# Expert stage of a graph and mixture-of-experts layer: the loop over pairs of token tiles written out on four engines

**Trace summary.** How to read it: one execution, slowest core, us unless ns; L and a number is a source line. 1 busy time by engine, 2 the same in 40 slices (tenths; PEclk the granted TensorE clock), 3 DMA queues, 4 the chain that set the end, 5 groups by cost and what they waited for, 6 DMA issues and landing times.

```text
span 1732.6 us, 34031 instructions
## 1 busy us (share of the span) xinstructions
PE 1530.2 (88%) x13070; PEld 682.4 (39%) x13072; DVE 1053.8 (61%) x2239; ACT 933.1 (54%) x1113; POOL 732.7 (42%) x414
## 2 busy tenths in 40 slices
PE   5588899999999999988899899999999999629896
PEld 2243343333434343323643233333333333517775
DVE  4367666666666666611534688788888864624543
ACT  2244688788888888777120255555555555112332
POOL 2000488878888888877283680000000000042323
PEclk9899999999999999999885699999999999559998
DMA  9934102021120202020382331101110110031110
GB/s 217 272 104 136 47 8 55 15 48 48 20 56 7 55 8 55 1 86 7 115 245 77 109 110 32 29 5 32 29 32 5 29 44 8 0 94 46 51 40 11
DMA packets 83576, 103.54 MB, mean 60 GB/s; under 512 B 50316, under 2 KB 61518, under 8 KB 82736
## 3 DMA queue, kind: packets, MB, share of 16 engines
q1 hardware_dynamic: 66112, 60.32, 13.5%
q0 software_dynamic: 10640, 34.53, 7.1%
q10 hardware_dynamic: 6688, 6.82, 1.2%
HBM read 74.78 MB, written 33.86 MB: 63 GB/s over the span
## 4 chain that ended last, share of the span: by engine, by line
PE 48%; POOL 30%; DVE 11%; issue 5%; DMA 3%; ACT 2%; SPq 0%; POOLq 0%; DVEq 0%; ACTq 0%
POOL arena L599 29%; PE ps L853 13%; PE ps L961 12%; PE ps L831 5%; DVE amax L1246 4%; PE ps L841 3%; ACT arena L740 2%; PE ps L1122 2%; PE ps L1033 2%; PE ps L1114 2%; DVE arena L1313 2%; PE ps L1116 1%; PE ps L1115 1%; PE ps L1124 1%; PE ps L1123 1%
## 5 line engine op out<-in xcount | busy, mean ns | idle before, releaser
L853 PE MATMUL ps<-arena 96*32 96x512 f16 (+3 forms) x7168 | 695.7, 391 | 39.3 <-DVE amax L1240 14.3
L740 ACT ACTIVATE arena<-ps 128x1024 f32<-128x1024 f32 x512 | 522.1, 1021 | 332.0 <-PE ps L853 326.4
L599 POOL TENSOR_TENSOR arena<-arena 128x1024 f32<-128x1024 f32 x224 | 527.7, 2356 | 261.9 <-ACT arena L740 232.0
L961 PE MATMUL ps<-arena 128*64 128x512 f32 (+1 forms) x2048 | 532.3, 598 | 10.1 <-ACT arena L740 9.9
L853 PEld LDWEIGHTS ps<-arena 96*32 96x32 f16 (+3 forms) x7168 | 276.8, 102 | 599.5 <-issue 222.0
L1240 DVE CUSTOM_DVE_ANT_0 arena<-ps,arena 128x512 bf16<-128x512 f32 x512 | 341.4, 691 | 94.3 <-PE ps L853 92.5
L1246 DVE TENSOR_REDUCE amax<-ps 128x1 f32<-128x512 f32 x512 | 331.4, 687 | 101.2 <-PE ps L853 99.2
L720 ACT ACTIVATE ps<-arena 128x1024 f32<-128x1024 uint8 x258 | 265.1, 1028 | 10.8 <-PE ps L903 2.7
L964 PE MATMUL ps<-arena,ones 128*32 128x512 f32 x1024 | 265.3, 596 | 0.0
L639 POOL DMA_INDIRECT sorted_tokens<-arena,slot_row x16 | 15.7, 978 | 491.5 <-DVE slot_row L1452 487.0
L961 PEld LDWEIGHTS ps<-arena 128*64 128x64 f32 (+1 forms) x2048 | 124.3, 123 | 113.2 <-ACT arena L740 40.7
(11 more groups left out here) (145 smaller groups left out, 1233.2 us busy)
## 6 DMA issues: line engine op xcount, KB each, us to landing
arena<-in_L_ffn_W POOLq DMA_DIRECT2D x32, 512.0 KB, 4.3
arena<-in_adj POOLq DMA_DIRECT2D x16, 512.0 KB, 20.4
arena<-gnn_q SPq DMA_DIRECT2D x21, 256.0 KB, 5.1
gnn_q<-arena SPq DMA_DIRECT2D x16, 256.0 KB, 6.8
gnn_k<-arena SPq DMA_DIRECT2D x16, 256.0 KB, 4.5
gnn_v<-arena ACTq DMA_DIRECT2D x16, 256.0 KB, 4.5
arena<-gnn_v SPq DMA_DIRECT2D x8, 512.0 KB, 6.1
arena<-gnn_k SPq DMA_DIRECT2D x7, 512.0 KB, 4.3
```

Source lines behind the costliest of these rows:

```text
L599: pool.tensor_tensor(total, first, A.p[:, n % RING, :], ALU.add).then_inc(A.s.summed, 1)
L740: nc.scalar.activation(A.p[:, n % RING, :].rearrange("p (a b) -> p a b", a=2), ps[:, slot:slot + 2, :], ACT.Exp, scale=A.scale).then_inc(A ...
L853: m = pe.matmul(bank[c:c + A.dim, :], weights[:, c:c + A.dim], moving, start=start, stop=stop, skip_group_check=onto)
L961: m = pe.matmul(acc[A.dim * half:A.dim * (half + 1), :], A.v[p][:, kt, :], pr, start=first_kt, stop=last_kt)
```

**Starting point.**

- median of 3 runs: 1732.29 us (1731.69 to 1733.29)
- the profiled execution: 1734.35 us, its span 1732.6 us
- expert tiles, first turned tile to the end: 1547.3 to 1732.6 us
- the ten passes of the loop: about 1558.8 to 1708.3 us
- two passes, 1603.10 to 1633.05 us: 29.95 us: PE busy 27.03, weight loads 21.87, DVE 14.88, ACT 8.71, POOL 9.34
- share of the chain that ended last, 1560 us on: lines 1114 to 1124 of PE 79.3%, its line 1087 4.0%, issue 9.1%
- instruction queues, whole span: q8: 94 packets, 1.54 MB; q14: 42 packets, 0.34 MB

**Computes.**

```python
x = x + gnn(layernorm(x), adj)
h = layernorm(n + attention(n))          # n = layernorm(x)
probs = softmax(h @ gate_W + gate_b)
idx, gw = argmax(probs), max(probs)
hid = gelu(h @ W1[idx] + b1[idx])        # 256 -> 1024
x = x + gw * (hid @ W2[idx] + b2[idx])   # 1024 -> 256
```

**Change tried.** On SP, ACT, PE and DVE the hardware loop becomes a loop of Python, so that ten copies of its body stand one after the other in the instruction stream and `i` is a constant in each. The register loads of the experts' numbers and the weight addresses that hang on them stay. POOL's part was straight code already.

```diff
-            with sp.Fori(0, TILE_PAIRS - 1) as i:
+            for i in range(TILE_PAIRS - 1):
                 for p in range(2):
                     sp.wait_ge(s_sT, i * 2 + (p + 1))
                     load_sorted(2 * i + (2 + p), p)
...
-            with act.Fori(0, TILE_PAIRS - 1) as i:
+            for i in range(TILE_PAIRS - 1):
                 for p in range(2):
                     gelus(p, 2 * i + (2 + p))
...
-            with pe.Fori(0, TILE_PAIRS - 1) as i:
+            for i in range(TILE_PAIRS - 1):
                 e = experts_of(2 * i, 4)
                 turn(1, 2 * i + 3)
                 hidden_and_out(0, 2 * i + 2, 2 * i, e[2], e[0])
                 turn(0, 2 * i + 4)
                 hidden_and_out(1, 2 * i + 3, 2 * i + 1, e[3], e[1])
...
-            with dve.Fori(0, TILE_PAIRS - 1) as i:
+            for i in range(TILE_PAIRS - 1):
                 e = experts_of(2 * i, 4)
                 for n, p in ((1, 1), (2, 0)):
```

**Effect.** About level: a run takes 0.4% less time than it did.

The median went from 1733.57 to 1727.16 us (8 runs of each kernel); the ratio is 0.996, its 95% interval 0.9947 to 0.9972. The profiled execution has a span of 1726.7 us in place of 1732.6, and its first turned tile starts at 1547.95 in place of 1547.31 us, so the expert tiles take 178.75 us in place of 185.29. In these two executions all of the gain lies there.

What follows compares the result with a forecast made beforehand. PE was taken to set the pace, busy 27.03 of 29.95 us in two passes. Branch 0.9 plus loop exit 0.4, about 1.3 us off 1732.29, with a small lean to the odd-pass term, gave 1730.7 us, between 1727.0 and 1733.2.

Steps and rivals of the forecast that it cites:

- the other engines' streams lie off the path: In the loop's passes: DVE and ACT have slack, so their shorter streams, and SP's, do not set the time.
- The branch: At the head of each pass on PE: its removal saves about 0.1 us, nine times, 0.9 us.
- Waits on register values: In mid-pass on PE: no gap of a size to matter, so constants there bring nothing visible.
- Leaving the loop: In PE's 1.19 us gap behind the loop: may be 0.4 us of it, which goes.
- The 0.7 us that odd passes pay beyond even ones: At odd heads, five times, 3.4 us: likelier because four numbers straddle two aligned groups of 16 bytes, so it stays.
- a rhythm of fetching that goes with the loop: Other reading of the odd heads' extra: it goes, about 1727.6 us; 0.27 given for faster by over 0.2%.
- Ten bodies that must be fetched: In each pass: a 0.5 us stall net of the branch, about 1737 us; 0.07 given for slower by over 0.2%.
- The argument against a cost: Against fetch stalls: straight attention code took 30 packets in 300 us, faster than the tiles need, without such PE waits.

**Why the prediction had the right engine and the wrong prices.**

The kernel was forecast at 1730.7 us, 1.6 us under the 1732.29 from which the forecast started, and most likely unchanged; it took 1727.16 us, 6.4 us under the 1733.57 of the kernel before. The main cause is work that the sequencer of PE no longer does around the turns: the branch back at the head of each pass (the stretch ahead of its first turn), and the register work for wait values and for the load's address. With the loop written out on PE alone the kernel gained 5.4 us; with it written out on the three others and kept on PE it gained nothing that can be told from noise (1732.86 against 1733.5 us), so the claim that the other engines' streams lie off the path was right.

**The branch was priced at 0.1 us, from the difference between the first head of the loop (0.75 us), which no branch precedes, and a later head with even `i` (0.85).** This is the step that failed. In a loop of two passes with five pairs, the heads that lost only their branch fell by about 0.33 us (in even passes from 0.85 to between 0.48 and 0.55, in odd ones from 1.52 to between 1.16 and 1.21), which agrees with the add of 32 ns and the branch of 215 ns that the trace of before lists, with some time after each. The two heads that were compared differ in more than the branch. In the trace of before the sequencer takes 0.95 us from its first instruction of the first head to the turn, and 1.20 at an even head (1618.06 to 1619.26 us): the first head has a MOVE that sets the loop up, which the later ones lack. Of these times 0.20 and 0.35 us pass while the last matmul ahead still runs, and only the rest, 0.75 and 0.85, is a gap on PE. The list would have shown it: it prices each instruction of the sequencer, where a gap shows only their sum less what is hidden. The Trainium skill, page Advanced Engine Details and Errata, section Control Flow Timing, gives about 108 ns for a compare and branch; this trace has 215 where it is taken and 83 where it falls through, and the measurement decides.

**Waits on register values were held to cost nothing, since no gap of a size to matter stood in mid-pass.** That step failed too. The visible gap was 0.16 us or none, but the stretch from the turn to the first W1 matmul fell from between 0.55 and 0.60 us to about 0.27 to 0.35. The bars of the turn's two matmuls covered the rest. Two turns in a pass make that half a microsecond, as much as at the head. In the loop of two passes, which kept its tile numbers in a register, the stretch stayed at 0.54 to 0.6 us.

**Leaving the loop was put at 0.4 us of the gap of 1.19 behind it.** That gap fell to 0.94, by 0.25 us.

**The 0.7 us that odd passes pay beyond even ones was taken for the place of the four numbers in memory, which stays.** Right. In both traces a load from a 16-byte boundary takes 0.33 to 0.36 us and one from between two takes 1.00 to 1.02. With odd passes reading an aligned copy, all ten took 0.33 to 0.35 us, PE's waits at the heads fell from 6.8 to 3.4 us, and the kernel took 1724.02 us. The other case, a rhythm of fetching that goes with the loop, was put at about 1727.6 us. That the measured time lies beside it, and just inside the range, is luck: the difference between odd and even passes stayed.

**Ten bodies that must be fetched were named as the way to a slower kernel, at 0.5 us a pass net of the branch.** The cost was real, somewhat smaller, and came in another place: no head waits for instructions, but the 72 matmuls of a half pass (one turn and what follows it) take 6.2 to 6.4 us in place of 6.1, some 0.4 us in a pass together. The gain that stood against it was not 0.1 us but 1.0. The argument against a cost, that straight attention code draws packets faster than the tiles will need, did not hold either: 15 packets moved in the 144 us of the passes, about the rate of 30 in 300 us, and not one but one and a half for each pass.

The account of a pass, from the traces: heads 0.5 us less, behind the two turns together 0.5 us less, matmuls 0.4 us more; two passes went from 29.95 to 28.71 us, 0.62 us for each. Ten passes give 6.2 of the 6.4 us. What makes the matmuls slower is instructions that come by for the first time: a loop of five passes over two pairs took 6.21 to 6.40 us for a half pass in its first pass and 6.10 to 6.16 in the others, in which no instruction packet moved, and ended 1.6 us under the kernel before. How a first coming slows single matmuls was not shown.

**What to carry to other kernels.**

Price a loop by the list of its sequencer instructions, and not by a gap between matmuls: the engine runs behind its sequencer, and part of the work is hidden or wrongly attributed. Writing the loop out paid here on the engine that set the pace, which ran dry at each head and waited on values from registers; it cost some 0.4 us a pass for instructions that now come by for the first time, against 1.0 gained, and on the engines with slack it changed nothing that could be measured. Where numbers are loaded into registers in groups, lay them so that each group starts on a boundary: here that took another 3.1 us off, half as much as writing out the loops.

**What the runs showed of the hardware that was not expected.**

A branch back was cheap only while its target was still there. Over one pair of tiles (about 25 KB of instructions, 14 packets of 16.4 KB for nine bodies more) or over two pairs it took 0.2 us, and no packet of PE's instruction queue moved from 1590 us to the end of the loop. Over five pairs it took 3.4 us, with the head's gap 4.88 us; the five bodies were fetched again (8 packets in the loop's first pass, 9 from the branch on), and a kernel with eight branches fewer became 5.6 us slower than the one before. Three and four pairs were not tried. The Trainium skill, page Runtime: NRT & Kernel Launch, section Instruction fetch mechanics, says that a taken branch whose target lies outside the current window of two pages forces a fetch before execution goes on, and gives PE 128 KiB, refilled in blocks of 16 KiB. The trace agrees with the fetch by the 3.4 us and with the blocks by packets of 16.4 KB; if a page is such a block, it does not agree with a window of two, as two pairs, some 51 KB by the estimate above, stayed, and the measurement decides. The 128 KiB are not tested: five bodies, some 127 KB by the same estimate, lie too near to them.

A register load of four numbers took 0.33 us on a 16-byte boundary (counted from the start of the list) and 1.00 us 8 bytes off it. The two shorter loads, on a boundary too and each at a single place of the kernel, took longer than the aligned four: 0.77 us for three numbers and 0.73 for two after.
